# A gated graph network on one core: the place of the next step's aggregate products in steps 2 to 4, and of one shift in the vector stream

## The edit

In slots 2 to 4 TensorE makes the aggregate for the next step between the state's and the aggregate's half of the update gate's products, where it was made ahead of the candidate's products before. In the same slots ScalarE does the first half of `normalise` (where the slot has one) ahead of taking `g_hi`, and VectorE makes `g_lo` behind the new state and the candidate's input. In the slots outside the opening, VectorE does `shift_and_squares` ahead of `row_statistics`, mask and statistics. Only few slots have both: slot 7, with the shift of group 5 and the statistics of group 6, and slot 33, with the shift of group 14 and the statistics of group 15.

```diff
--- before.py
+++ after.py
@@ -61,6 +61,8 @@
     STATISTICS, NORMALISE, SQUARES, TAKE = 8, 6, 4, 2
     FIRST_STAGES = {(3, STATISTICS): 1, (3, NORMALISE): 2, (3, SQUARES): 3, (3, TAKE): 6, (4, STATISTICS): 2,
                     (5, NORMALISE): 7, (5, TAKE): 11}
+
+    BETWEEN = (2, 3, 4)
 
     STORE_SQUARES = 4
 
@@ -637,12 +639,15 @@
                         first_state(st)
                 if s == 1:
                     take_transposed(EARLY[2])
+                if s in BETWEEN:
+                    for st in first_steps(s, it, NORMALISE):
+                        normalise(st, 0)
                 for st in prepared(s, it, "aggregate", "late"):
                     aggregate_hi(st)
                 if s == 1:
                     first_state(EARLY[2])
                     v_part_hi(2)
-                if opening:
+                if opening and s not in BETWEEN:
                     for st in first_steps(s, it, NORMALISE):
                         normalise(st, 0)
                 if s == 0:
@@ -886,10 +891,10 @@
                     scale(EARLY[1])
                     row_statistics(EARLY[2])
                 if not opening:
+                    shift_and_squares()
                     for st in first_steps(s, it, STATISTICS):
                         row_statistics(st)
                     statistics_and_mask()
-                    shift_and_squares()
                 for st in leaving(s, it):
                     square_state(st)
                 for st in gates(s - 1, it):
@@ -909,8 +914,9 @@
                     shift_and_squares()
                 if s == 1:
                     new_state(EARLY[0])
-                for st in prepared(s, it, "aggregate", "late"):
-                    aggregate_lo(st)
+                if s not in BETWEEN:
+                    for st in prepared(s, it, "aggregate", "late"):
+                        aggregate_lo(st)
                 if s == FINAL.n:
                     final_candidate_input(FINAL)
                 for st in gates(s - 1, it):
@@ -1042,8 +1051,14 @@
                 for ps, cols in zip(Z_BANKS, HALVES) if st.n == FINAL.n else [(ps_z, slice(0, COLS))]:
                     if st.n:
                         state_part(st, ps, 1, False, cols=cols)
+                    if st.n in BETWEEN:
+                        aggregates_between(st)
                     aggregate_part(st, ps, 1, False, cols=cols).then_inc(z_made[st.l], 1)
 
+
+            def aggregates_between(st):
+                for following in prepared(st.n, st.it, "aggregate", "late"):
+                    aggregate(following)
 
             def keep_busy(n):
 
@@ -1109,7 +1124,8 @@
                     pe.wait_ge(h0_done, 1)
                     make_v(2)
                     transposes("early")
-                aggregates("late")
+                if s not in BETWEEN:
+                    aggregates("late")
                 transposes("late")
                 for st in gates(s - 2, it):
                     if st.n == FINAL.n:
```

## The program it belongs to

```python
def _gru_cell(inp, h, w_ih, w_hh, b_ih, b_hh):
    gi = inp @ w_ih.T + b_ih
    gh = h @ w_hh.T + b_hh
    i_r, i_z, i_n = jnp.split(gi, 3, axis=-1)
    h_r, h_z, h_n = jnp.split(gh, 3, axis=-1)
    r = jax.nn.sigmoid(i_r + h_r)
    z = jax.nn.sigmoid(i_z + h_z)
    n = jnp.tanh(i_n + r * h_n)
    return (1.0 - z) * n + z * h
...
A = (adj != 0).astype(x.dtype)
h = jnp.maximum(_layernorm(x, axis=-1), 0.0)
for i in range(3):
    m = jnp.einsum('bnd,de->bne', h, weight[i])
    aggr = jnp.einsum('bst,bsd->btd', A, m)
    h = _gru_cell(aggr, h, w_ih, w_hh, b_ih, b_hh)
return x + h
```

## Where the time went without the edit

| what | value |
|---|---|
| time, median of 3 runs | 287.77 us (286.36 to 288.11) |
| the profiled execution's own time | 286.26 us |
| its span in the profile | 284.2 us |
| TensorE matmuls, busy | 270.6 us (95%) |
| VectorE, busy | 212.5 us (75%) |
| ScalarE, busy | 192.3 us (68%) |
| GpSimd, busy | 157.0 us (55%) |
| chain that ended last, TensorE's share | 70% |

### One profiled run, no edit

The page is one execution under the profiler, slowest core; times in us unless marked ns, Lnnn a source line. Parts: engine busy times, 40 slices in busy tenths (PEclk is TensorE's granted clock), DMA queues, the critical chain, the costliest instruction groups (busy, mean ns, idle before and its releaser), DMA issues.

```text
span 284.2 us, 5073 instructions
## 1 busy us (share of the span) xinstructions
PE 270.6 (95%) x1429; PEld 224.7 (79%) x1429; DVE 212.5 (75%) x464; ACT 192.3 (68%) x348; POOL 157.0 (55%) x132
## 2 busy tenths in 40 slices
PE   6998989989999999999999999999999999999992
PEld 5677768867888888888888888888888888888781
DVE  3789887765977877786987778788667675665684
ACT  3677856666568586868678686866867757665642
POOL 2355544565275858476464847565655745642552
PEclk9999999999999999999999999999999999999997
DMA  6473153302325163534526163543316164240024
GB/s 182 123 188 81 32 121 85 92 0 63 88 68 121 38 111 113 88 97 92 129 62 132 66 107 117 84 104 84 64 40 111 38 105 77 42 70 6 0 39 111
DMA packets 108470, 23.94 MB, mean 84 GB/s; under 512 B 88224, under 2 KB 106784, under 8 KB 108448
## 3 DMA queue, kind: packets, MB, share of 16 engines
q1 hardware_dynamic: 106576, 22.76, 37.4%
q10 hardware_dynamic: 1872, 0.92, 1.1%
HBM read 16.06 MB, written 7.60 MB: 83 GB/s over the span
## 4 chain that ended last, share of the span: by engine, by line
PE 70%; DVE 3%; issue 2%; ACT 2%; POOL 1%; ACTq 0%; DVEq 0%; POOLq 0%
PE ps_g L994 12%; PE ps_z L1003 6%; PE ps_z L1001 6%; PE ps_z L1002 6%; PE ps_r L1001 6%; PE ps_r L1003 6%; PE ps_r L1002 6%; PE ps_t L942 4%; PE ps_in L1001 3%; PE ps_in L1002 3%; PE ps_hn L1001 3%; PE ps_in L1003 3%; PE ps_hn L1003 3%; PE ps_hn L1002 3%; DVE h L798 1%
## 5 line engine op out<-in xcount | busy, mean ns | idle before, releaser
L387 POOL TENSOR_TENSOR zd<-z,zd 128x512 f32<-128x512 f32 x47 | 60.3, 1283 | 40.8 <-DVE zd L792 40.5
L779 DVE SCALAR_TENSOR_TENSOR rh<-ps_hn,bh,r 128x512 f32<-128x512 f32 x48 | 36.0, 749 | 46.7 <-ACT r L552 40.5
L393 POOL TENSOR_TENSOR h_lo<-h,h_hi 128x512 fp32r<-128x512 f32 x29 | 37.6, 1297 | 42.8 <-ACT h_hi L605 42.8
L571 ACT ACTIVATE ps_n<-rh,bi 128x512 f32<-128x512 f32 x47 | 32.5, 692 | 19.9 <-DVE rh L785 19.9
L605 ACT CAST h_hi<-h 128x512 fp32r<-128x512 f32 x29 | 18.0, 622 | 34.4 <-DVE h L798 34.4
L994 PEld LDWEIGHTS ps_g<-mask_all,nat 128*128 128x128 f32 x256 | 32.9, 191 | 7.6 <-ACT nat L521 5.5
L552 ACT ACTIVATE r<-ps_r,b_rz 128x512 f32<-128x512 f32 x48 | 32.9, 685 | 8.4 <-PE ps_r L1003 8.2
L792 DVE TENSOR_TENSOR zd<-h,ps_n 128x512 f32<-128x512 f32 x45 | 30.8, 684 | 9.7 <-ACT ps_n L571 7.2
L994 PE MATMUL ps_g<-mask_all,nat 128*128 128x128 f32 (+1 forms) x256 | 34.3, 277 | 2.8 <-ACT nat L521 2.8
L546 ACT CAST g_hi<-ps_g 128x512 fp32r<-128x512 f32 x48 | 28.1, 586 | 8.8 <-PE ps_g L994 8.5
L770 DVE TENSOR_TENSOR g_lo<-ps_g,g_hi 128x512 fp32r<-128x512 f32 x48 | 32.9, 686 | 0.8 <-ACT g_hi L546 0.4
(11 more groups left out here) (133 smaller groups left out, 634.1 us busy)
## 6 DMA issues: line engine op xcount, KB each, us to landing
adj_raw<-in_adj_dram SPq DMA_DIRECT2D x16, 256.0 KB, 3.4
x_all<-in_x_dram SPq DMA_DIRECT2D x15, 256.0 KB, 3.1
x_squares<-in_x_dram SPq DMA_DIRECT2D x56, 64.0 KB, 2.3
out_dram<-x_squares SPq DMA_DIRECT2D x56, 64.0 KB, 2.0
bounce<-relu_squares SPq DMA_DIRECT2D x13, 256.0 KB, 2.0
h<-bounce SPq DMA_DIRECT2D x52, 64.0 KB, 2.6
out_dram<-out_rows ACTq DMA_DIRECT2D x1, 256.0 KB, 2.9
w_nat<-in_L_gnn_weight_dram SPq DMA_DIRECT2D x1, 192.0 KB, 3.6
```

Of the source, the lines that this page charges most:

```text
L387: pool.tensor_tensor(zd[st.ring][:, :], z_sb[st.ring][:, :], zd[st.ring][:, :], ALU.mult) \
L393: pool.tensor_tensor(h_lo[st.l + 1][st.parity][:, :], state(st.l + 1, st)[:, :], h_hi[st.l + 1][st.parity][:, :].bitcast(f32), ALU.subtract) \
L571: act.activation(ps_n[st.n % 2][:, :], rh[st.ring][:, :], ACT.Tanh, bias=bi[:, 2:3]).then_inc(n_done[st.l], 1)
L779: dve.scalar_tensor_tensor(out=rh[st.ring][:, :], in0=ps_hn[:, :], scalar=bh[:, 2:3], in1=r_sb[st.ring][:, :], op0=ALU.add, op1=ALU.mult). ...
```

## Measured

About level: a run takes 0.49% less time than it did.

The changed kernel takes 286.01 us (median of 12 runs, 284.58 to 286.84), against 286.56 us for the kernel before in the same rounds (12 runs, 286.08 to 288.42). The ratio is 0.9951, with a 95% interval of 0.9928 to 0.9974: 0.5% faster, about 1.4 us. The profiled span fell from 284.2 to 282.7 us. The timed runs of every kernel here lie in two groups, some 1.7 us apart, and a median depends on how many runs fall in each: the medians differ by 0.55 us, the means (287.04 and 285.69 us) by 1.35 us, as the ratio does.

What follows compares the result with a forecast made beforehand. TensorE was taken to bound the kernel, with time to win only from its waits in the opening: 1.2 us there plus 0.9 us in slot 7, 2.1 less a little, so 2.0 us, giving 285.8 us (range 284.4 to 287.5).

Steps and rivals of the forecast that it cites:

- TensorE bounds the kernel, and what is won in the opening reaches the end: Whole kernel: from 80 us on TensorE has no gap, so time comes only from its waits in the opening.
- The three waits ahead of the aggregates of slots 2 to 4 go: TensorE, slots 2 to 4: six own-step matmuls first should remove waits of 0.76, 0.55 and 1.17 us, 2.5 us together.
- In slot 7 nearly all of the 0.9 us that ScalarE waits for the shift comes back: Slot 7: shift first returns nearly all of normalise's 0.90 us; of TensorE's 1.31 us wait 0.4 us remain.
- Slot 33 neither gains nor loses: Slot 33: TensorE has no gap there, so nothing is gained or lost.
- Of the 2.5 us of waits in slots 2 to 4, 1.2 us are left as a gain: Opening: part of the 2.5 us removed comes back as later waits, leaving about 1.2 us.
- the prediction's own list: Update gate late about 0.5 us in slots 3 and 4 each, low part 0.3 (slot 2), transposed state 0.4 (slot 5).
- ScalarE is nearly as tight as TensorE in slots 2 to 4: Slots 2, 3: ScalarE takes the aggregate behind half a normalise of 0.88 us, so its stream comes hardly earlier.
- The strongest way to end slower: Slots 2 to 4: late high and low parts cost 3.8 us for 2.5 removed, slot 7 returns nothing; 289.1 us.

## Afterwards

### Why the prediction was right in its result and wrong in one size

The forecast was 285.8 us, 2.0 us or 0.7% less; measured were 286.01 us and 0.5% (0.3 to 0.7%), within the range and on the forecast side. That the two times lie only 0.2 us apart is partly luck: the forecast set out from 287.77 us, the median of three runs, and over twelve runs the kernel before has 286.56 us. The fair comparison is that of the gain, 2.0 us forecast against 1.4 us timed and 1.73 us in the trace from step 2 to step 47. Its terms, one by one:

**TensorE bounds the kernel, and what is won in the opening reaches the end.** Right. Counted from step 2, the changed kernel is 1.73 us ahead at step 8, and at step 47 it is still 1.73 us ahead.

**The three waits ahead of the aggregates of slots 2 to 4 go.** Right. They were 0.76, 0.55 and 1.17 us, and none of the three aggregates waits after the change: six matmuls of the own step fill the time until the transposed state is there.

**In slot 7 nearly all of the 0.9 us that ScalarE waits for the shift comes back.** Right, with 1.02 us for 0.9, and this is the larger part of the measured gain. With the shift put first alone, step 7 fell from 6.56 to 5.54 us, TensorE's wait for the reset product fell from 1.31 to 0.29 us, and the kernel took 1.04 us less from step 2 to the last step. The shift reads what was finished long before; it stood behind statistics that nothing in the next microseconds needed, and ScalarE's normalise, the reset gate and TensorE's next products queued behind it.

**Slot 33 neither gains nor loses.** Right: from step 8 to step 47 both kernels take 213.28 us.

**Of the 2.5 us of waits in slots 2 to 4, 1.2 us are left as a gain.** This term was mis-sized: it measured 0.72 us from step 2 to step 6, and 0.73 us with the moved aggregates alone. Nor does the prediction's own list give 1.2 us: the update gate late by 0.5 us in slots 3 and 4 each, the aggregate's low part by 0.3 us and the transposed state by 0.4 us in slot 5 make 1.7 us, and 2.5 less 1.7 is 0.8. That this 0.8 lies near the measured 0.72 is luck as well, as both ends of the sum were off. The three waits cost more than their 2.5 us of marked idle time: against a step without waits, 5.53 us, steps 2 to 4 of the kernel before were 3.3 us too long. And more came back than was listed. Against the 0.23 us from product to product, the listed waits came to 0.21 us (low part), 0.24 and 0.46 us (update gate in slots 3 and 4) and 0.34 us (transposed state), less than forecast. The largest was not on the list: 0.65 us in slot 4, for a new state that VectorE made late behind the layer norm's shift and squares in its slot 3.

What the prediction missed is VectorE, whose stream it counts only for the low part. VectorE's difference of step 3 (old state minus candidate, which GpSimd then multiplies) started 16.36 us behind step 2, 0.16 us later than before (16.20), though TensorE was 1.22 us ahead by step 4. That place sets the rest: in the changed kernel and in five variants (the moved aggregates alone; ScalarE's high part first; most of two groups' normalise left out; the squares later; these last three together), step 6 began 8.37 to 8.40 us behind it, over difference, multiply, new state, two ScalarE instructions, update gate, transposed state and aggregate, and ahead of it in VectorE's stream stood row statistics, mask and statistics of the next group. With the difference alone put ahead of them it started 2.0 us earlier and step 6 began 10.14 us behind it; 0.26 us came back, as the new state still stood behind the statistics. With that, ScalarE's high part ahead of normalise, and the squares transposed last in slot 3, the steps from 2 to 5 took 23.59 us in place of 24.73, which is 1.86 us less than before in place of 0.72. So the main cause of the smaller gain is shown: the layer norm's side work stands ahead of the recurrence in VectorE's and ScalarE's streams, and once TensorE no longer waits at the old place, it waits behind that. Four steps without waits would take 22.12 us; what holds the last 1.5 us was not traced further.

**ScalarE is nearly as tight as TensorE in slots 2 to 4.** Half right. With ScalarE's high part taken first, 0.34 us came back, and with most of the normalise of two groups left out 0.49 us. But adding the high part first and the squares later to that second relief gave no more (24.23 us against 24.24): ScalarE was no longer the limit there.

**The strongest way to end slower** was that late high and low parts put 3.8 us in front of the next reset gate's products. It did not come: in the changed kernel the fourth product of step 3's reset gate, the first that needs these parts, began 0.44 us behind the third, where products without a wait follow each other by 0.23 us. So 0.21 us was lost there, 0.09 and 0.02 us in the next two steps, and slot 7 gave its time back.

### What to carry to other kernels

A wait that is removed from an engine gives back only what the next slowest chain allows: here 0.72 us, where 2.5 us were marked as idle. Look for an instruction behind which a later event stands at one fixed distance in the variants. If the links between the two follow each other without a gap, what stands ahead of that instruction in its own stream is a candidate for the limit, even on an engine that is idle a quarter of the time (VectorE is 76% busy here); a fixed distance alone shows nothing, as both may hang on something earlier. Moving the instruction decides it. Put side work that nothing needs soon (statistics of a later group) behind the links of the recurrence in each engine's stream, and try such orders together, since one alone may show little: here three orders gave 0.34, -0.04 and 0.26 us alone and 1.14 us together.

### What the runs showed of the hardware

Small VectorE instructions on SBUF did not end before the GpSimd instruction beside them had ended. The shift on 128x4 elements takes 0.15 us in slot 7, but 0.72 us in slot 3 of the changed kernel: from 34.46 to 35.18 us, with GpSimd's multiply from 33.88 to 35.16 us. The addition of the epsilon, also 128x4, takes 0.17 us, and 0.84 us in slot 4, to 39.83 us, where GpSimd's subtraction runs to 39.80 us. The reset product, which reads PSUM and one SBUF tile, took its usual 0.75 us under the same multiply. The Trainium skill, "SBUF — State Buffer", section "SBUF: two separate sides", says that VectorE and GpSimd share one pair of SBUF ports under an exclusive lock, which concerns a VectorE instruction in a two-port mode, or with two SBUF inputs against a GpSimd instruction that reads SBUF, and that the one that comes second fully blocks. The shift has two SBUF inputs, and its end at 35.18 us, against 35.16 us for the multiply, agrees with that. The two slow instructions stand ahead of the late new state and of the difference, and so lengthen the side work there; no run here takes that away, so what it is worth is not shown.
